# A conditioned sequence block on one core: five runs of zero products instead of nine in the head, and another order of the work on four engines

**Profiler page.** The page is one execution under the profiler, slowest core; times in us unless marked ns, Lnnn a source line. Parts: engine busy times, 40 slices in busy tenths (PEclk is TensorE's granted clock), DMA queues, the critical chain, the costliest instruction groups (busy, mean ns, idle before and its releaser), DMA issues.

```text
span 256.3 us, 3934 instructions
## 1 busy us (share of the span) xinstructions
PE 248.8 (97%) x1280; PEld 206.1 (80%) x1280; DVE 192.7 (75%) x464; ACT 185.2 (72%) x345; POOL 88.0 (34%) x139
## 2 busy tenths in 40 slices
PE   6899999999999999999999999999999999999994
PEld 5696777888888888888888888888888888887882
DVE  3999989899968986799669967898579775235222
ACT  4589998589499946997499928993799645765530
POOL 3368329660446043331606080705244003300000
PEclk9999999999999999999999999999999999999999
DMA  7999900240020002000200020000200020002002
GB/s 218 412 405 396 356 3 4 60 187 3 6 76 0 3 1 82 1 3 0 82 3 0 0 81 5 1 0 0 84 0 0 0 84 1 0 0 84 0 0 82
DMA packets 9331, 17.44 MB, mean 68 GB/s; under 512 B 864, under 2 KB 5088, under 8 KB 9184
## 3 DMA queue, kind: packets, MB, share of 16 engines
q1 hardware_dynamic: 8880, 16.78, 17.9%
q10 hardware_dynamic: 432, 0.43, 0.5%
HBM read 13.01 MB, written 4.19 MB: 67 GB/s over the span
## 4 chain that ended last, share of the span: by engine, by line
PE 88%; DVE 7%; issue 1%; DMA 1%; POOL 0%; DVEq 0%; POOLq 0%
PE ps_h L1095 12%; PE ps_ff L1095 12%; PE ps_h L1097 12%; PE ps_h L1096 11%; PE ps_ff L1097 11%; PE ps_ff L1096 11%; PE ps_p L1095 3%; PE ps_q L1177 3%; PE ps_q L1187 3%; PE ps_p L1097 3%; PE ps_p L1096 3%; PE ps_p L1138 2%; PE ps_ff L1217 2%; DMA pk<-in_pk 1%; DVE stats_a L494 1%
## 5 line engine op out<-in xcount | busy, mean ns | idle before, releaser
L896 ACT ACTIVATE h<-ps_h,pk 128x512 f32<-128x512 f32 x64 | 44.2, 691 | 50.1 <-PE ps_h L1097 41.9
L641 DVE TENSOR_TENSOR hl<-h,hh 128x512 fp32r<-128x512 f32 x64 | 43.9, 708 | 27.7 <-ACT hh L897 27.7
L1095 PE MATMUL ps_h<-vh,w1l 128*128 128x512 f32 x128 | 51.8, 404 | 0.1
L1095 PE MATMUL ps_ff<-hh,w2l 128*128 128x512 f32 x128 | 51.6, 403 | 0.0
L1097 PE MATMUL ps_h<-vh,w1h 128*128 128x512 f32 x128 | 50.3, 393 | 0.0
L1097 PE MATMUL ps_ff<-hh,w2h 128*128 128x512 f32 x128 | 50.2, 392 | 0.0
L1096 PE MATMUL ps_h<-vl,w1h 128*128 128x512 f32 x128 | 50.1, 391 | 0.0
L1096 PE MATMUL ps_ff<-hl,w2h 128*128 128x512 f32 x128 | 49.8, 389 | 0.0
L897 ACT ACTIVATE hh<-ps_h,pk 128x512 fp32r<-128x512 f32 x64 | 43.8, 685 | 0.0
L1097 PEld LDWEIGHTS ps_h<-vh,w1h 128*128 128x128 f32 x128 | 24.1, 188 | 5.6
L1097 PEld LDWEIGHTS ps_ff<-hh,w2h 128*128 128x128 f32 x128 | 24.0, 188 | 5.6
(11 more groups left out here) (163 smaller groups left out, 464.8 us busy)
## 6 DMA issues: line engine op xcount, KB each, us to landing
y<-in_xt SPq DMA_DIRECT2D x8, 512.0 KB, 11.0
xs<-in_xr SPq DMA_DIRECT2D x7, 512.0 KB, 13.2
out_y<-y SPq DMA_DIRECT2D x14, 256.0 KB, 2.5
wall<-in_wall SPq DMA_DIRECT2D x1, 1280.0 KB, 10.9
w<-in_w SPq DMA_DIRECT2D x2, 512.0 KB, 9.1
h<-in_w SPq DMA_DIRECT2D x2, 512.0 KB, 13.0
wall<-in_wall SPq DMA_DIRECT2D x3, 256.0 KB, 5.7
xs<-in_xr SPq DMA_DIRECT2D x2, 256.0 KB, 3.8
```

The source lines that it names most:

```text
L641: dve.tensor_tensor(hl[:, f % HS, :], h[:, f % HS, :], hh[:, f % HS, :].bitcast(F32), ALU.subtract)\
L896: act.activation(h[:, f % HS, :], ps_h[:, f % 2, :], ACT.Gelu_apprx_tanh, bias=vec(V_B1 + f))
L1095: pe.matmul(dst, wl, ah, start=start, stop=False)
```

**Old kernel.**

- time, median of 3 runs: 258.45 us (258.37 to 258.50)
- the profiled execution: its time, and its span: 258.06 us, 256.3 us
- TensorE matmul busy: 248.8 us, 97% of the span
- VectorE busy: 192.7 us, 75%
- ScalarE busy: 185.2 us, 72%
- GpSimd busy: 88.0 us, 34%
- TensorE's waits, all: 3.4 us: 2.0 for the zeros, 0.6 for weights of the modulation, 0.5 for the low part of the state, 0.3 for the new y
- granted clock of TensorE: 1.00 in every slice

**Reference program.**

```python
mod = t @ Wm + bm
shift_a, scale_a, gate_a, shift_ff, scale_ff, gate_ff = jnp.split(mod, 6, axis=-1)
y_mod = _ln(y) * (1 + scale_a[:, None]) + shift_a[:, None]
a_y = _s5(y_mod, Lam_re, Lam_im, B_re, B_im, C_re, C_im, D_diag, log_step)
y = y + gate_a[:, None] * a_y
cond = t @ Wc + bc
scale_c, shift_c = jnp.split(cond, 2, axis=-1)
y_norm = _ln(y) * (1 + scale_c[:, None]) + shift_c[:, None]
y_mod = y_norm * (1 + scale_ff[:, None]) + shift_ff[:, None]
h = jax.nn.gelu(y_mod @ W1 + b1)
ff_y = h @ W2 + b2
return y + gate_ff[:, None] * ff_y
```

**Modification.** Of the nine runs of `keep_busy` five are left: the first three, one between the parts of the remaining modulation, and one between the second drive product of group 1 and the last low parts of W2. The orders of the head on GpSimd, VectorE, ScalarE and TensorE are other ones: among others the low part of the first state is made before the second state and before the first `add_skip`, the gate's part of the modulation is taken earlier, all of the remaining modulation is done ahead of the first state products, `make_rest` stands ahead of `make_y1(0, 0)`, `turn_y1(0, 0)` ahead of `turn_x(1, 0)`, and `rotate_cos(1, 0)` behind `low_u(1, 1)`. The orders in the loop change too: `sum_states` of a group stands one `f2` earlier, and `add_skip` and `make_y1` stand ahead of `make_out`. No other operation is added or taken away.

```diff
--- before.py
+++ after.py
...
@@ -713,174 +713,171 @@
...
             stats_of_x(1, 1)
+            rotate_cos(0, 0)
             rotate_sin(0)
-            rotate_cos(0, 0)
             make_drive(0)
-            rotate_sin(1)
             scan(0)
             dve.wait_ge(k_r2_made, 1)
             dve.wait_ge(c_tmp_made, 1)
             dve.scalar_tensor_tensor(out=ct[:, :], in0=cab[:, 0, :], scalar=c(28), in1=c_tmp[:, :], op0=ALU.mult,
                 op1=ALU.add).then_inc(ct_made, 1)
-            make_gate()
+            rotate_sin(1)
             rotate_cos(0, 1)
-            dve.wait_ge(gate_made, 1)
-            step('gate_d', dve.tensor_tensor(gate_d[:, :, :], mod[:, GATE_A:SHIFT_F, :], pk[:,
-                V_DD:V_DD + ND].unsqueeze(2).to_broadcast([P, ND, NB]), ALU.mult))
             back_cos(0)
             make_drive(1)
+            back_sin(0)
+            scan(1)
+            back_cos(1)
+            make_state(0)
+            high_state(0)
             dve.wait_ge(c_high, 1)
             dve.tensor_tensor(ctl[:, :], ct[:, :], cth[:, :].bitcast(F32), ALU.subtract).then_inc(c_low, 1)
-            scan(1)
-            after('gate_d')
-            dve.wait_ge(scale_made, 1)
-            dve.tensor_tensor(skip_scale[:, :, :], gate_d[:, :, :], mod[:, SCALE_A:SHIFT_A, :], ALU.mult)\
-                .then_inc(skip_made, 1)
-            back_sin(0)
-            after('gate_d')
-            dve.wait_ge(shift_made, 1)
-            dve.tensor_tensor(skip_shift[:, :, :], gate_d[:, :, :], mod[:, SHIFT_A:GATE_A, :], ALU.mult)\
-                .then_inc(skip_made, 1)
-            back_cos(1)
-            make_state(0)
+            low_state(0)
             back_sin(1)
-            high_state(0)
             make_state(1)
-            add_skip(0, 0)
-            low_state(0)
+            make_rest()
             high_state(1)
             low_state(1)
+            add_skip(0, 0)
             add_skip(0, 1)
             make_y1(0, 0)
             make_y1(0, 1)
-            make_rest()
             stats_of_y1(0, 0)
             low_u(1, 0)
-            low_u(1, 1)
             normalise_first_y1(0)
             stats_of_y1(0, 1)
+            low_u(1, 1)
             rotate_cos(1, 0)
             normalise_first_y1(1)
+            add_skip(1, 0)
             stats_of_x(2, 0)
+            stats_of_x(2, 1)
             low_v(0, 0)
-            stats_of_x(2, 1)
             low_v(0, 1)
+            rotate_cos(1, 1)
             rotate_sin(2)
-            rotate_cos(1, 1)
-            add_skip(1, 0)
             make_drive(2)
             scan(2)
+            back_cos(2)
             low_h(0, 0)
-            back_cos(2)
-            add_skip(1, 1)
             back_sin(2)
             make_state(2)
             high_state(2)
             low_state(2)
-            low_h(0, 1)
+            add_skip(1, 1)
             make_y1(1, 0)
             make_y1(1, 1)
+            low_h(0, 1)
+            low_u(2, 0)
+            low_u(2, 1)
             stats_of_y1(1, 0)
             stats_of_y1(1, 1)
-            low_u(2, 0)
-            low_u(2, 1)
+            rotate_cos(2, 0)
             low_h(0, 2)
-            low_h(0, 3)
-            rotate_cos(2, 0)
-            add_skip(2, 0)
-            low_h(0, 4)
             for k in range(3, NG + 3):
-                add_skip(k - 1, 1)
+                low_h(k - 3, 3)
+                low_h(k - 3, 4)
                 stats_of_x(k, 0)
                 rotate_sin(k)
                 rotate_cos(k - 1, 1)
                 make_drive(k)
                 scan(k)
                 low_h(k - 3, 5)
-                low_h(k - 3, 6)
+                stats_of_x(k, 1)
                 back_cos(k)
                 back_sin(k)
+                low_h(k - 3, 6)
                 make_state(k)
-                low_h(k - 3, 7)
                 high_state(k)
                 low_state(k)
-                stats_of_x(k, 1)
                 low_v(k - 2, 0)
                 low_v(k - 2, 1)
+                add_skip(k - 1, 0)
+                low_h(k - 3, 7)
+                add_skip(k - 1, 1)
+                make_y1(k - 1, 0)
+                make_y1(k - 1, 1)
                 make_out(k - 3)
-                make_y1(k - 1, 0)
                 low_h(k - 2, 0)
-                make_y1(k - 1, 1)
                 low_u(k, 0)
                 low_h(k - 2, 1)
                 low_u(k, 1)
+                rotate_cos(k, 0)
                 stats_of_y1(k - 1, 0)
                 stats_of_y1(k - 1, 1)
-                rotate_cos(k, 0)
-                add_skip(k, 0)
                 low_h(k - 2, 2)
-                low_h(k - 2, 3)
-                low_h(k - 2, 4)
@@ -993,101 +990,101 @@
...
-            swap_drive(0, 1)
+            make_skip(0, 0)
             act.wait_ge(cab_loaded, 16)
             act.wait_ge(k_i2_made, 1)
             act.activation(c_tmp[:, :], cab[:, 1, :], ACT.Copy, scale=sc[:, 29:30]).then_inc(c_tmp_made, 1)
+            low_w(0)
+            swap_drive(0, 1)
+            swap_scanned(0)
+            high_w2(0)
+            act.wait_ge(ct_made, 1)
+            act.activation(cth[:, :], ct[:, :], ACT.Copy).then_inc(c_high, 1)
             high_w1(2)
             high_w1(3)
-            act.wait_ge(ct_made, 1)
-            act.activation(cth[:, :], ct[:, :], ACT.Copy).then_inc(c_high, 1)
-            swap_scanned(0)
-            high_w2(0)
+            swap_scanned(1)
+            make_skip(0, 1)
             high_w2(1)
-            swap_scanned(1)
-            make_skip(0, 0)
-            make_skip(0, 1)
             low_w(1)
+            act.preload_act_table(ACT.Gelu_apprx_tanh)
             high_w2(2)
-            act.preload_act_table(ACT.Gelu_apprx_tanh)
             low_w(2)
             high_w2(3)
+            low_w(3)
             high_u(1, 0)
             high_u(1, 1)
-            low_w(3)
+            low_w(4)
             make_skip(1, 0)
-            make_skip(1, 1)
-            low_w(4)
             low_w(5)
             make_v(0, 0)
+            make_skip(1, 1)
             swap_drive(1, 0)
+            make_v(0, 1)
             high_v(0, 0)
-            make_v(0, 1)
             high_v(0, 1)
             swap_drive(1, 1)
             low_w(6)
             low_w(7)
...
-            for k in range(3, NG + 2):
-                make_v(k - 2, 1)
+            make_v(1, 1)
+            for k in range(3, NG + 3):
                 high_v(k - 2, 0)
                 high_v(k - 2, 1)
+                gelu(k - 3, 7)
                 gelu(k - 2, 0)
+                high_u(k, 0)
                 gelu(k - 2, 1)
-                high_u(k, 0)
+                make_skip(k, 0)
+                high_u(k, 1)
                 gelu(k - 2, 2)
-                high_u(k, 1)
-                make_skip(k, 0)
                 gelu(k - 2, 3)
                 make_skip(k, 1)
+                swap_drive(k, 0)
                 gelu(k - 2, 4)
-                swap_drive(k, 0)
+                swap_drive(k, 1)
                 normalise_y1(k - 1, 0)
-                swap_drive(k, 1)
                 gelu(k - 2, 5)
                 normalise_y1(k - 1, 1)
+                make_v(k - 1, 0)
+                swap_scanned(k + 1)
                 gelu(k - 2, 6)
-                swap_scanned(k + 1)
-                gelu(k - 2, 7)
-                make_v(k - 1, 0)
+                make_v(k - 1, 1)
@@ -1260,91 +1257,90 @@
             modulate_scale()
             modulate_shift()
             turn_x(0, 0)
+            modulate_gate()
+            turn_x(0, 1)
             modulate_drive()
-            turn_x(0, 1)
+            sum_drive(0, 0)
+            sum_low_w(0)
+            sum_drive(0, 1)
+            modulate_rest(0)
+            modulate_rest(1)
             keep_busy(3)
-            sum_low_w(0)
-            sum_drive(0, 0)
-            sum_drive(0, 1)
-            modulate_gate()
-            modulate_rest(0)
-            keep_busy(4)
-            modulate_rest(1)
-            keep_busy(5)
             modulate_rest(2)
             sum_low_w(1)
             modulate_rest(3)
+            modulate_rest(4)
+            sum_states(0, 0)
             sum_low_w(2)
-            keep_busy(6)
-            sum_states(0, 0)
             sum_states(0, 1)
-            modulate_rest(4)
+            sum_low_w(3)
+            turn_y1(0, 0)
             turn_x(1, 0)
-            turn_y1(0, 0)
             turn_x(1, 1)
-            sum_low_w(3)
+            sum_low_w(4)
             turn_y1(0, 1)
-            sum_low_w(4)
             sum_low_w(5)
             turn_yn(0, 0)
             sum_drive(1, 0)
-            keep_busy(7)
-            keep_busy(8)
+            sum_low_w(6)
             turn_yn(0, 1)
             sum_drive(1, 1)
-            sum_low_w(6)
+            keep_busy(4)
             sum_low_w(7)
             f1(0, 0)
             f1(0, 1)
             f1(0, 2)
             f2(0, 0)
             f1(0, 3)
-            f1(0, 4)
             sum_states(1, 0)
             sum_states(1, 1)
+            turn_x(2, 0)
```

(157 more changed lines are left out.)

6 lines of the change are left out of this document (removed).

**Estimate beforehand.** VectorE was taken to bound the head and a full TensorE the loop, so an earlier first layer product shortens the end equally. Gains of 0.31 + 0.44 + 0.44 = 1.2 us gave 257.2 us, range 255.8 to 258.7.

**After the run.** New time over old: 1.0136, so slower.

The changed kernel takes 262.88 us (median), the kernel before 258.41 us beside it: 1.0136 times as long, 95% interval 1.0091 to 1.0181. It is slower by 4.5 us, outside the range that was forecast. Some executions of a kernel take over 1.5% longer than its fastest; the medians here hold all executions, the ratios are taken without those.

The account below looks back on a forecast made before the run.

Parts of the forecast that it names:

- TensorE stays full in the loop, as its work there is unchanged: Loop: TensorE has no free time (24.00 us busy from 70 to 94 us), so an earlier first layer product shortens the end equally.
- The strongest way to slower: Loop: TensorE waits 0.4 us in six groups for low h and new y; 2.4 us back, 259.6 us; slower 0.13.
- VectorE brings the new y at an unchanged time: Head, up to the new y: VectorE has the same work in another order, its end taken as unchanged.
- Three pieces worth 1.2 us: Head, behind the new y: modulation sum moves into the scanned-values wait (0.31 us); transposed-y and drive-product waits go (0.44 us each).
- Most of the time of the zero products that were taken out becomes waiting: Head, TensorE: four zero runs removed are 3.7 us, a ceiling and not the gain, since most becomes waiting.

**Why the prediction was wrong.**

The main cause of the slowdown is the loop, and in it one place: VectorE's statistics of the new y stand behind a rotation that waits for a product of TensorE, while TensorE asks for the normalised y earlier than before. The trace of the changed kernel has TensorE waiting 0.64 us for it in each of four groups and 0.23 us in a fifth, and a group takes 28.4 us instead of 27.54 us. With the statistics put back ahead of the rotation, and nothing else, the kernel took 258.7 us instead of 262.9 us, and the stretch from the first W1 product to the last W2 product fell from 218.02 to 214.12 us, against 213.75 us before the change. With the two moves alone made in the kernel before (the rotation ahead of the statistics, the first transposition of the normalised y two blocks earlier), it took 271.7 us instead of 258.8 us.

- **"TensorE stays full in the loop, as its work there is unchanged": wrong, and the step that decided.** Unchanged work and a full engine say how long a group takes if nothing is late; they don't say how much slack each operand has. The diff showed both moves: the rotation ahead of the statistics on VectorE, and the transposition of yn three blocks of W1 and W2 products earlier on TensorE. In the trace before, VectorE had already waited 0.94 us for the drive product ahead of that rotation, but with the statistics done. GpSimd's four small operations behind the statistics take 2.0 us there and 3.3 us after the change. The slack can be read off: in the trace before, ScalarE had the normalised y ready at 110.06 us and TensorE took it up at 115.98 us, 5.9 us later. In the changed kernel it was ready at 114.50 us and taken up at 114.55 us, behind a wait. With the statistics put back it was ready at 111.87 us and taken up at 112.43 us, 0.6 us later. So the new loop leaves 0.6 us of this slack even without that move of the rotation, mostly because TensorE asks earlier, and the rotation ahead of the statistics takes more than that. From the first W1 product to the last W2 product the changed loop cost 4.27 us.
- **The strongest way to slower: right in kind, wrong in place and too small.** The forecast named late deliveries in the loop of 0.4 us in six groups, 2.4 us in all, but by the last low part of h and the new y, and gave a slower kernel a chance of 0.13. TensorE's list of waits in the changed kernel has 0.2 us for the low part of h, once, and 0.4 us for the new y, once.
- **VectorE brings the new y at an unchanged time: wrong by 1.5 us** (27.29 us instead of 25.82 us). VectorE waited 1.46 us for the second rows of x, and took them up at 8.13 us instead of 6.96 us. This wait varied with the execution, not with the order alone: with the new head it was 1.5, 0.5, 1.6, 1.4 and 0 us in five traces, with the old head 0, 1.0 and 0.6 us in three. Of the 1.5 us, 1.3 are idle time of VectorE; how much of it the lower clock brought has no measurement of its own.
- **Three pieces worth 1.2 us behind it: they went, but the term was too large.** Both waits of 0.44 us are gone, and the modulation's sum of 0.31 us runs before the new y. But neither trace lists a wait of VectorE for scanned values there, into which the sum was to go, and the forecast left out that `add_skip(1, 0)`, 0.68 us on VectorE, moved in ahead of the low part of v. From the start of the new y to the end of the low parts of v it is 12.34 us before and 11.57 us after, 0.8 us less; to the first W1 product it is 12.62 and 11.63 us, 1.0 us less. With the late start this left the first W1 product at 38.92 us, 0.48 us later than before, instead of 1.2 us earlier.
- **Most of the time of the zero products that were taken out becomes waiting: incomplete.** They also hold the clock, which the forecast left out. The kernel before had a mean clock of 0.997 or more in 14 of 38 executions beside the experiments, and 0.987 or less in 9. Among 25 of them that were measured together, those at 0.997 or more had a median of 258.3 us, and those at 0.986 and 0.987 took 259.9 to 260.8 us. With four of its runs of zeros left out and nothing else, it took 261.0 us, at 0.980 or less every time. Kernels with the new head, with or without four zeros put back ahead of the first drive product, were at 0.987 or less in 26 of 28 executions. At the same clock, 0.985 to 0.987, the new head with the loop mended took 258.5 us (median of eight) against 260.2 us for the kernel before (median of four): so the new head, with what else the new loop changes, is worth about 1.7 us there. The clock takes about as much: 1.9 us between these two clocks in the kernel before, and in the changed kernel 262.8 and 263.0 us at 0.984 and 0.987 against 261.2 us in one execution at 0.991.

That the new head makes the clock fall more often is shown by those counts; how much of this is its order and how much its fewer zeros was not separated. Why it falls near 10 us is open: four zero products put back at some 14 us came too late and made the kernel 1.0 us slower, and four put in at 7 us moved the fall to 12 us and made it longer in the traced execution. Part of it may not be the kernel's: the twelve zero products at the start of TensorE, the same in every kernel here, took 4.36 to 5.49 us in the eight traces, and the two traces without a fall in the head had the shortest and the longest of these times. The Trainium skill, page "TensorE: Matmul & The Clock Gate", section "What's actually happening", says that the slow clock is the default and that activity releases it. The traces agree for the start: of the twelve zero products in the trace before, those up to about 5 us started some 0.43 us apart and the later ones 0.23 us apart, though the profile's granted clock reads 1.00 in all of that stretch. What keeps the clock up is not told by these traces: with the four zero products put in at 7 us it fell at 12 us, after TensorE had been busy without a gap from 4 to 10 us, behind waits of 0.48 and 0.60 us, and did not fall in the trace of the kernel before, which has a wait of 0.64 us near 7 us.

GpSimd's 0.55 us instead of 0.20 us for an operation on 128x4 numbers, beside VectorE's low parts of h, agrees with what the Trainium skill, page "SBUF — State Buffer", section "SBUF: two separate sides", states: a VectorE operation with two inputs in SBUF and a GpSimd operation that reads SBUF exclude each other for a whole instruction. No run here changed this overlap alone, so its share of the 0.85 us a group isn't separated.

**What to carry to other kernels.**

An engine without free time in a loop is a state that the order of the others keeps up. Before judging a reordering, take each operand that this engine consumes, and add up from the trace what stands between its first input and its use: if an operation that waits for the full engine itself moves ahead of one that feeds it, the slack is gone even though no work was added. Products of zeros are worth their place when they hold the clock; leaving them out needs a run with several executions, since the mean clock of one says little.

**What the runs showed of the hardware that was not expected.**

- The granted clock in the head varies from execution to execution of one kernel: 0.974 to 1.000 for the kernel before, in 38 executions, with times from 257.7 to 264.3 us.
- More work on TensorE did not always hold it: with four more zero products at 7 us in the new head, seven of ten executions had a mean clock of 0.954 to 0.965 and took 264.4 to 267.5 us.
- The second load of x, 256 KB, issued at 1.62 us in every trace, landed 4.4 to 6.6 us later.
- The twelve zero products with which TensorE starts took 4.36 to 5.49 us in eight traces, the same products in every kernel.
- An operation of GpSimd on 128x4 numbers took 0.20 us alone and 0.55 us beside VectorE's subtraction of two 128x512 tiles.
